# A two-layer graph network on one core: the last 200 nodes as two chunks of 120 and 80

**Profile.** How to read it: one execution, slowest core, us unless ns; L and a number is a source line. 1 busy time by engine, 2 the same in 40 slices (tenths; PEclk the granted TensorE clock), 3 DMA queues, 4 the chain that set the end, 5 groups by cost and what they waited for, 6 DMA issues and landing times.

```text
span 2225.5 us, 37644 instructions
## 1 busy us (share of the span) xinstructions
PE 1911.3 (86%) x9200; PEld 1567.8 (70%) x9200; DVE 1475.9 (66%) x3240; ACT 1314.1 (59%) x2684; POOL 1623.2 (73%) x1672
## 2 busy tenths in 40 slices
PE   5988888888888788888678899899899898998995
PEld 4867666667666676676566777777777777877774
DVE  5665665665665655656545777777777777777775
ACT  6766665666665665666445565565565656565652
POOL 7777777777777777777277777777777777777770
PEclk9999999999999999999789999999999999999996
DMA  8998999999899999999377777777777777777761
GB/s 271 347 316 294 309 300 294 310 302 314 299 300 312 300 294 312 307 304 312 117 225 214 212 233 223 224 226 219 227 228 222 221 235 215 232 223 225 226 205 42
DMA packets 347272, 567.03 MB, mean 255 GB/s; under 512 B 47994, under 2 KB 213494, under 8 KB 347206
## 3 DMA queue, kind: packets, MB, share of 16 engines
q1 hardware_dynamic: 266972, 347.29, 48.9%
q0 software_dynamic: 79872, 218.21, 31.8%
q10 hardware_dynamic: 362, 0.85, 0.1%
HBM read 499.67 MB, written 66.49 MB: 254 GB/s over the span
## 4 chain that ended last, share of the span: by engine, by line
POOL 48%; issue 17%; DMA 17%; PE 10%; DVE 5%; ACT 2%; DVEq 1%; ACTq 0%; POOLq 0%
POOL m_all L410 48%; DMA m_all<-in_x,src_p 8%; DMA m_all<-y_scratch,src_u 7%; PE bank L770 4%; PE bank L795 2%; DVE bank L1074 1%; DVE m_all L1062 1%; PE bank L684 1%; ACT m_all L542 1%; DMA win_i<-in_dst 1%; PE bank L742 1%; PE bank L724 1%; DVE m_lo L1079 0%; PE bank L752 0%; DVEq L1033 0%
## 5 line engine op out<-in xcount | busy, mean ns | idle before, releaser
L410 POOL DMA_INDIRECT m_all<-y_scratch,src_u x832 | 804.9, 967 | 293.7 <-issue 230.7
L410 POOL DMA_INDIRECT m_all<-in_x,src_p x816 | 801.1, 982 | 248.6 <-issue 229.8
L828 PE MATMUL bank<-w1m_sb,e_all 128*128 128x256 f32 x2080 | 548.3, 405 | 75.4 <-DVE m_lo L1079 70.5
L770 PE MATMUL bank<-m_all,sel 128*128 128x257 f32 x1664 | 463.3, 403 | 142.6 <-ACT m_all L542 141.5
L1062 DVE TENSOR_TENSOR m_all<-bank,m_all 128x512 f32<-128x512 f32 x416 | 286.2, 691 | 322.8 <-DMA m_all<-in_x,src_p 289.0
L828 PEld LDWEIGHTS bank<-w1m_sb,e_all 128*128 128x128 f32 x2080 | 392.2, 200 | 145.8 <-DVE m_lo L1079 63.2
L770 PEld LDWEIGHTS bank<-m_all,sel 128*128 128x128 f32 x1664 | 305.4, 195 | 266.6 <-ACT m_all L542 159.8
L569 ACT ACTIVATE m_hi<-bank 128x512 fp32r<-128x512 f32 x416 | 248.3, 597 | 392.8 <-DVE bank L1074 385.3
L542 ACT ACTIVATE m_all<-m_all 128x512 f32<-128x512 f32 x416 | 261.8, 629 | 351.1 <-DVE m_all L1062 350.2
L1074 DVE TENSOR_TENSOR bank<-bank,m_all 128x512 f32<-128x512 f32 x416 | 290.3, 698 | 249.7 <-DMA m_all<-y_scratch,src_u 217.5
L795 PE MATMUL bank<-w1m_sb,ez 128*128 128x256 f32 x1248 | 334.3, 392 | 6.0 <-issue 5.7
(11 more groups left out here) (129 smaller groups left out, 1955.3 us busy)
## 6 DMA issues: line engine op xcount, KB each, us to landing
e_all<-in_edge SPq DMA_DIRECT2D x416, 256.0 KB, 5.2
e_all<-in_edgeT SPq DMA_DIRECT2D x208, 256.0 KB, 3.7
ez<-in_edgeT SPq DMA_DIRECT2D x104, 384.0 KB, 4.6
z_scratch<-zc SPq DMA_DIRECT2D x104, 384.0 KB, 6.1
e_all<-z_scratch SPq DMA_DIRECT2D x104, 256.0 KB, 3.9
e_all<-in_edgeT SPq DMA_DIRECT2D x104, 128.0 KB
e_all<-z_scratch SPq DMA_DIRECT2D x104, 128.0 KB
m_all<-y_scratch,src_u POOLq DMA_INDIRECT x832, 3.7
```

The source lines that it names most:

```text
L410: pool.indirect_dma_start(out=m_sb[n % ROUND][:, t, :], out_offset=None, in_=table, in_offset=bass.IndirectOffsetOnAxis(ap=sources(g, u), ...
L770: return pe.matmul(psum[:, 0:D + 1], selection[:, u, :].bitcast(F32), m_all[:, slot, u % 2, 0:D + 1], start=(u == 0), stop=(u == TILES - 1 ...
L828: last = pe.matmul(z_bank(s)[:, t * D:(t + 1) * D], eT_sb[s % ERING][:, k, t * P:(t + 1) * P], w1m_sb[:, k, :], start=(k == 0), stop=(k == ...
```

**Starting point.**

| | before |
|---|---|
| median of 3 runs | 2229.15 us |
| profiled execution, its time / its span | 2227.26 / 2225.5 us |
| mean granted clock of TensorE | 0.957 of full speed |
| PE, POOL, DVE, ACT busy | 86%, 73%, 66%, 59% of the span |
| POOL idle ahead of its first gather of layer 1 | 40.44 us |

**Computes.**

```python
# layer 0
agg  = segment_sum(relu(x[src] + edge_attr), dst)
h    = x + (x + agg)
f    = bn2(h + gelu(bn1(h) @ W1.T + b1) @ W2.T + b2)
x1   = layernorm(x + f)
# layer 1
m    = gelu((x1[src] + edge_attr) @ W1m + b1m) @ W2m + b2m
agg  = segment_sum(m, dst) / max(degree, 1)
u    = gelu(agg @ W1u + b1u) @ W2u + b2u
out  = layernorm(x1 + layer_norm(x1 + u, gamma, beta))
```

**Modification.** The last 200 nodes become two chunks, R of 120 nodes and R+1 of 80, of one block each. Their starts are set in sub-steps after the last edge: 0 and 4 in layer 0 (`END_A`), 3 and 7 in layer 1 (`END_B`). Chunk R needs the sums of all groups but the last, chunk R+1 those of all groups. Their tiles lie in message slots that are free by then, their small statistics tiles are their own, and each has two PSUM banks of its own, so they wait for no other chunk's buffers and the two halves of layer 1's first product go to two banks. The transposed inputs of the 200 nodes are loaded once, early, into the place of `w2u_sb`, and `w2u` is loaded between the layers instead of at the start. In layer 1 the sums of the last two groups are turned and added at other sub-steps: before, three groups later (M+4 and M+8, added one sub-step on), now at M+1 and M+5 (added at M+2 and M+6). The second normalisation's root of the last three chunks is taken at offsets 25 and 26 by itself; before, a chunk's was taken together with the first root of the next chunk.

```diff
-    C = -(-N // CHUNK)
+    R = N // CHUNK
+    ROUNDS = R + 1
+    left = N - R * CHUNK
+    C = R + 2
-    chunks = [(c * CHUNK, min(CHUNK, N - c * CHUNK)) for c in range(C)]
-    need = [min(G, PER_ROUND * (c + 1) + 1) for c in range(C)]
+    chunks = [(c * CHUNK, CHUNK) for c in range(R)] + [(R * CHUNK, left - ENDING), (N - ENDING, ENDING)]
+    need = [PER_ROUND * (c + 1) + 1 for c in range(R)] + [G - 1, G]
+ENDING = 80
+END_A, END_B = (0, 4), (3, 7)
+    def due(at, offset, i, s, starts=()):
+        q, r = divmod(at + offset, ROUND)
+        found = [i - q] if r == s and (not known(i) or 0 <= i - q < R) else []
+        return found + [R + e for e, start in enumerate(starts) if known(i) and M + start + offset == i * ROUND + s]
 ...
         def node_bank(c, i):
-            return bank[(4 if known(c) and c == C - 1 else 2) + i]
+            return bank[(4 + 2 * (c - R) if ending(c) else 2) + i]
+        def v_bank(c, half):
+            return bank[4 + 2 * (c - R) + half if ending(c) else 3]
 ...
# TensorE, layer 1
-                if j == 0 and (not known(i) or 0 <= PER_ROUND * before[0] + before[1] < G):
+                if j == 0 and (not known(i) or 0 <= PER_ROUND * before[0] + before[1] < G - 2):
                     turn_group(G, *before)
+                if j == 1 and known(i) and G - 2 <= PER_ROUND * i + q - 2 < G:
+                    turn_group(G, *divmod(PER_ROUND * i + q - 2, PER_ROUND))
                 node_b(i, s)
 ...
# VectorE, layer 1
-                if j == 1 and (not known(i) or 0 <= PER_ROUND * before[0] + before[1] < G):
+                if j == 1 and (not known(i) or 0 <= PER_ROUND * before[0] + before[1] < G - 2):
                     accumulate_group(G, *before, KD)
+                if j == 2 and known(i) and G - 2 <= PER_ROUND * i + q - 2 < G:
+                    accumulate_group(G, *divmod(PER_ROUND * i + q - 2, PER_ROUND), KD)
                 node_b(i, s)
 ...
+                for offset, first in ((25, True), (26, False)):
+                    for c in due(B_AT, offset, i, s, END_B):
+                        if known(c) and c >= R - 1:
+                            (rows, blocks), (dev, n), m = rows_of(c), dev_b(c), small(c)
+                            for k, step in enumerate(deviation(m, rows, first, slice(blocks, 2 * blocks))):
+                                chain(step, dev, n + (18 if first else 24) + k)
+                            if not first:
+                                if c < R:
+                                    dve.wait_ge(b_o, c)
+                                negative_mean(m, rows, slice(blocks, 2 * blocks)).then_inc(b_nb, 1)
```

More of the change, by code:

```diff
@@ L183, in build @@
         nb_n = sb("nb_n", [P, BLK])
+        small_n = Small(st_n, mv_n, ve_n, rs_n, nt_n, nb_n)
+        some, some_x = sb("some", [1, CHUNK], F32R), sb("some_x", [1, left], F32R)
+        small_x = [Small(sb(f"st_x{e}", [P, 1, 6]), sb(f"mv_x{e}", [P, 2, 2]), sb(f"ve_x{e}", [P, 2]),
+                         sb(f"rs_x{e}", [P, 2]), sb(f"nt_x{e}", [P, 2]), sb(f"nb_x{e}", [P, 1])) for e in range(2)]
         node = sb("node", [P, 11, 2 * D])
@@ L199, in build, with message_slot, message_rows, tiles_a @@
         xa_l, xb_l = by_node(9), by_node(10)
+        nodes_a = Tiles_a(xt_n, h_n, xc_n, f_n, g_n, u_n, x1_n, x1T_n, y_n, xa_n, xb_n)
+        nodes_b = Tiles_b(q_n, g2_n, r_n, s_n, o_n, xa_l, xb_l, some)
+        def message_slot(e, i):
+            return m_all[:, 6 * e + i, :, 0:chunks[R + e][1]]
+        def message_rows(e, i, half):
+            return m_all[:, 6 * e + i, half:half + 1, 0:D]
+        def tiles_a(c):
+            if not ending(c):
+                return nodes_a
+            e = c - R
+            n0 = chunks[c][0] - R * CHUNK
+            h, xc, f, u = (message_slot(e, i) for i in range(4))
+            return Tiles_a(xt_x[:, :, n0:n0 + chunks[c][1]], h, xc, f, f, u, message_rows(e, 4, 0), xc,
+                           message_rows(e, 4, 1), message_rows(e, 5, 0), message_rows(e, 5, 1))
+        def tiles_b(c):
+            if not ending(c):
+                return nodes_b
+            e = c - R
+            n0 = chunks[c][0] - R * CHUNK
+            g2 = m_all[:, 6 * e + 1:6 * e + 3, :, 0:chunks[c][1]]
+            return Tiles_b(message_slot(e, 0), g2, message_rows(e, 3, 0), message_rows(e, 3, 1), message_rows(e, 4, 0),
+                           message_rows(e, 4, 1), message_rows(e, 5, 0), some_x[:, n0:n0 + chunks[c][1]])
+        def small(c):
+            return small_x[c - R] if ending(c) else small_n
         flat = node[:].rearrange("p i n -> p (i n)")
@@ L361, in node_a @@
-                if (c := due(A_AT, 22, i, s)) is not None:
+                    sp.dma_start(node_rows(xa_dram, c), t.xa[0:rows, :, :]).then_inc(xab_out, 16)
+                    sp.dma_start(node_rows(xb_dram, c), t.xb[0:rows, :, :]).then_inc(xab_out, 16)
+                for c in due(A_AT, 22, i, s, END_A):
                     sp.wait_ge(a_yr, c + 1)
-                    sp.dma_start(node_rows(y_dram, c), y_n[0:chunks[c][1] // 2, :, :]).then_inc(y_out, 16)
+                    sp.dma_start(node_rows(y_dram, c), tiles_a(c).y[0:rows_of(c)[0], :, :]).then_inc(y_out, 16)
@@ L365, in node_b @@
             def node_b(i, s):
[L366 to L372, removed]
@@ L373, in node_b @@
-                if (c := due(B_AT, 35, i, s)) is not None:
-                    sp.wait_ge(b_o, c + 1)
-                    sp.dma_start(node_rows(out, c), o_n[0:chunks[c][1] // 2, :, :]).then_inc(o_out, 16)
+                for c in due(B_AT, 0, i, s):
+                    if c:
+                        sp.wait_ge(b_r, c)
+                    else:
+                        sp.wait_ge(xab_out, 32 * C)
+                    sp.dma_start(xa_l[0:rows_of(c)[0], :, :], node_rows(xa_dram, c)).then_inc(xa_in, 16)
@@ new lines, in node_b @@
+                for c in due(B_AT, 8, i, s):
+                    if c:
+                        sp.wait_ge(b_s, c)
+                    sp.dma_start(xb_l[0:rows_of(c)[0], :, :], node_rows(xb_dram, c)).then_inc(xb_in, 16)
+                for e, start in enumerate(END_B):
+                    if i * ROUND + s == M + start:
+                        c = R + e
+                        rows, t = rows_of(c)[0], tiles_b(c)
+                        sp.wait_ge(added, 2 * M - PAIRS)
+                        sp.dma_start(t.xa[0:rows, :, :], node_rows(xa_dram, c)).then_inc(xa_x_in[e], 16)
+                        sp.dma_start(t.xb[0:rows, :, :], node_rows(xb_dram, c)).then_inc(xb_x_in[e], 16)
@@ L499, in node_a @@
                         act.wait_ge(a_xab, 2 * c)
[L500 to L502 removed]
+                    for b in range(blocks):
+                        last = act.activation(t.x1[0:rows, b, :], node_bank(c, 1)[0:rows, b * D:(b + 1) * D], ACT.Identity,
+                                              bias=m.nb[0:rows, b:b + 1], scale=m.rs[0:rows, b:b + 1])
                     last.then_inc(a_x1, 1)
[L504 to L505 removed]
+                for c in due(A_AT, 17, i, s, END_A):
+                    w, t = span(c)[1], tiles_a(c)
                     act.wait_ge(a_x1T, c + 1)
@@ L528, in node_b @@
                         act.wait_ge(o_out, 16 * c)
-                    for b in range(BLK):
-                        last = act.activation(o_n[0:rows, b, :], s_n[0:rows, b, :], ACT.Identity,
-                                              bias=nb_n[0:rows, b:b + 1], scale=rs_n[0:rows, BLK + b:BLK + b + 1])
+                    for b in range(blocks):
+                        act_scale = m.rs[0:rows, blocks + b:blocks + b + 1]
+                        last = act.activation(t.o[0:rows, b, :], t.s[0:rows, b, :], ACT.Identity,
+                                              bias=m.nb[0:rows, b:b + 1], scale=act_scale)
                     last.then_inc(b_o, 1)
+                for c in due(B_AT, 27, i, s, END_B):
+                    if known(c) and c >= R - 1:
+                        normalised(c)
+                for c in due(B_AT, 33, i, s):
+                    if not (known(c) and c >= R - 1):
+                        normalised(c)
             def move_edges(i, s):
@@ L688, in node_a @@
             def node_a(i, s):
-                if (c := due(A_AT, 2, i, s)) is not None:
+                for c in due(A_AT, 2, i, s, END_A):
                     pe.wait_ge(a_f, c + 1)
-                    if known(c) and c == C - 1:
-                        pe.wait_ge(added, M)
+                    if ending(c):
+                        if c == R:
+                            pe.wait_ge(added, M)
+                        else:
+                            pe.wait_ge(z_kept, G)
                     elif later(c):
@@ L703, in node_a @@
+                for c in due(A_AT, 9, i, s, END_A):
+                    rows, blocks = rows_of(c)
                     pe.wait_ge(a_u, c + 1)
-                    if later(c) and not (known(c) and c == C - 1):
+                    if later(c):
                         pe.wait_ge(a_yr, c)
```

(100 more changed lines are left out.)

264 lines of the change are left out of this document (148 added, 116 removed).

**After the run.** The edit hardly moved the run time (+0.34%).

The change made the kernel 0.34% slower: 2238.74 us median of 30 runs against 2231.74 us for 30 runs of the kernel before, ratio 1.0034 with a 95% interval of 1.0023 to 1.0046. That is some 7.5 us.

A forecast was written before the change was run, and what follows sets the result against it. The prediction took the kernel to be bound mostly by GpSimd's gathers, which the change leaves alone. It summed 5 us less at the change of layers and 7 us more in the tail, on 2229.15, to 2231 us, range 2219 to 2240.

The forecast's parts named there:

- the 0.5% that was given 0.82: Whole kernel: a time within 0.5% of before, chance 0.82; faster by over 0.5% had 0.11, slower 0.07.
- TensorE's part: Tail, up to TensorE's last product: it ends about 2 us later than its 2210.95.
- The change of layers: Between the layers: chunks R and R+1 start about 8 and 4 us sooner, the first gather only 5 us sooner.
- TensorE's pause before the turn: Tail, ahead of chunk 24's product: TensorE stands still about 5 us, as the turn waits for ScalarE's copy.
- more and smaller matmuls at half clock: Tail, on TensorE: more, smaller matmuls at a half clock cost some 3 us.
- waits saved: Tail, between 2187 and 2205: separate banks and the earlier start save 5 to 6 us of waits.
- VectorE's work behind the last product: Tail: chunk 24's and R's second statistics and roots, 2.6 us each root, make 10.4 us about 16.
- The sum: Whole kernel: 5 us less and 7 us more, 2 us on 2229.15, near 2231 us.
- The strongest way to the other side: Turn's wait hidden, TensorE at full clock, VectorE doing other roots while waiting: 2214 us; faster by over 0.5%, 0.11.

The follow-up runs named there:

- second execution of the changed kernel: The changed kernel run once more with no edit; 2237.59 us, ratio 1.0029 (1.0012 to 1.0046).

**Why the prediction was right in its range and short in its sum.**

The main cause of the loss is the tail, where layer 1's last chunks are finished behind the last gather. With the new layer 1 alone, layer 0 being as before, the kernel took 12.9 us more (ratio 1.0058); with the new layer 0 alone it took 5.4 us less (0.9976). The whole was 7.5 us slower, and the two halves add up to it. In the tail two things cost time. TensorE stands still once for 4.9 us and then works at half clock for 20 us or more: with the instruction that waits moved behind the product, nothing else changed, the kernel took 10.7 us less (ratio 0.9986 instead of 1.0034). And VectorE has 8.1 us more to do behind TensorE's last product. The measured time lay in the stated range and within the 0.5% that was given 0.82, but the forecast was 2 us more and it came to 7.5; and the sum came as near as that because two errors in TensorE's part went against each other, as shown below.

**The change of layers, forecast 5 us sooner: right in time, too small for the pause.** The forecast took 8 and 4 us of earlier start and gave part of it back to three chunks that share VectorE. Counted from the last gather of layer 0, the two chunks started 10.2 and 4.7 us sooner than the one chunk before. The pause of the gathers fell from 40.44 to 31.45 us in the changed kernel, and with the new layer 0 alone to 34.33. In time the new layer 0 alone gave 5.4 us, with a 95% interval from 2.0 to 8.7.

**TensorE's pause before the turn, forecast 5 us: right in size, wrong in its cost.** The sums of the last group but one are turned ahead of the first product of chunk 24, the last whole chunk of 242 nodes, and the turn waits for a copy that ScalarE reaches late; the trace shows TensorE idle for 4.88 us. The forecast added this as 5 us of waiting, took some 3 us for more and smaller matmuls at half clock, and took off 5 to 6 us for waits saved, so the last product was to end 2 us later. Counted from the last edge add, it ended 33.7 us behind it before, and 35.6 to 44.4 us behind it in the four profiled executions that have the pause, 38.8 us on average: 5.1 us later. This is one of two terms that were too small. What it missed is the clock. TensorE was granted 0.50 in the first 20 us behind the last add in each of the four, and 0.50 for 40 us in the first; before the change it was 0.95 in the second 10 us. With five unused matmuls in the pause, the wait still in place, the same stretch took 26.7 us, at a clock of 0.90 and then 1.00, and the kernel took 2225.33 us where the changed kernel took 2237.59 us on the same chip (ratios 0.9982 and 1.0029). With the turn moved behind the product, so that there is no pause at all, it took 25.2 us. So with the wait in place the clock alone is worth some 12 us (38.8 against 26.7). The waiting still costs: with the pause filled, chunk 24's product started 5.3 us later than without the pause and the last product ended 1.5 us later, because the filling matmuls had brought full clock by 2 us behind the last add, where without them it came more than 7 us behind it. The forecast's parts came out as minus 8.5 us instead of minus 2 to 3 for all but the pause (33.7 against 25.2 us), and as some 13.6 us instead of 5 for the pause. That the two errors largely offset each other was luck; the second, the price of the pause, is the step that failed.

The Trainium skill, TensorE: Matmul & The Clock Gate, section "What's actually happening", says that the clock passes half or all of its pulses according to how busy TensorE has been recently. The trace agrees in that it was 0.50 behind the pause and 0.90 with the same pause filled. It doesn't bear the rule out in full: in the second 10 us behind the last add TensorE was busy for 9.54 us and the clock stayed 0.50. The same section says that the same kernel, at its start, runs a different number of matmuls at the low clock from run to run. In this kernel's tail it was alike: 44.4 us in one execution of the changed kernel and 37.5 us in the next, with the clock at 0.50 throughout in the one and back in part in the other.

**VectorE's work behind the last product, forecast 16 us to the last normalisation instead of 10.4: right in kind, too small.** The second term. From the end of TensorE's last product to the end of the span it took 14.65 us before and 22.8 us in four of the runs with the new tail and all its instructions, 8.1 us more where the forecast had some 6; to the last normalisation it was 20.1 us instead of the forecast 16 in the second execution of the changed kernel. VectorE takes its work in order, and the second roots of chunk 24 and of the 120 nodes stand between the last product and the last chunk's own chain, as do their statistics and scalings. The forecast counted two roots more, at 2.6 us each; the traces show three more, five instead of two. The one it missed is the first root of the 120 nodes. Before, chunk 24's second root and the last chunk's first shared one set of instructions, which takes no longer for four columns than for one or two. The second execution of the changed kernel has 63 root instructions behind the last product, the kernel before 26: 37 more at about 0.2 us, an estimate of 7.3 of the 8.1 us. That the root instructions are on the path was shown by leaving 18 of them out: the stretch fell to 19.0 us, 3.8 us for 18 instructions. For the statistics and scalings the traces show only that they stand there.

**The sum.** Forecast: 5 us less and 7 us more, on the 2229.15 us of three runs (the thirty runs gave 2231.74). Measured: 5.4 us less and 12.9 us more, of which the traces put 8.1 us on VectorE's order and 5.1 us on TensorE. The strongest way to the other side was nearly this kernel with its pause gone: had the turn's wait been hidden, TensorE's part would have been 8.5 us shorter than before and VectorE's 8.1 us longer; with the turn moved the tail took 47.9 us against 48.4, and the kernel 0.14% less than before (0.9964 to 1.0008, not clear of no difference). VectorE doing the other chunks' second roots while it waits for the last product, which that way also asked for, did not happen in any run.

What stays open: how long layer 1's gathers take from first to last differed by 11 us between the traces. It was 1057 and 1060 us in the two with the old layer 1 and 1062 to 1069 us in the six with the new one. The two were also executions 4.5 and 6.1 us faster than the medians of their kernels, so this can be the choice of executions or a small cost of the new layer 1; no run here separates the two. Why the clock stayed at half for 20 us and more behind the pause, with TensorE busy nearly all the time, is open as well: the runs show that it hangs on the pause, and not by what.

**What to carry to other kernels.**

Where engines take their work in order, look at what each moved instruction waits for and at what stands behind it: here a small turn, put ahead of a large product, waited for a copy that came 5 us later. Price a pause of TensorE by what runs behind it at half clock as well as by its own length, and if it can't be moved away, try filling it: five useless matmuls gave back some 10 us. And splitting the last work into chunks shortens the chain through TensorE (8.5 us here, without the pause) but multiplies VectorE's small steps, which take about 0.2 us each whether they have one column or four. In such a tail, count the steps in front of the last chunk first, and see which chunks' roots can share one set of instructions.

**What the runs showed of the hardware that was not expected.**

- Behind a pause of 4.8 to 5.0 us, at a clock that was already 0.50, TensorE stayed at 0.50 for another 20 us or more in four executions of four, nearly all of it busy (9.54 of 10 us in the second stretch, at 0.50). Without the pause, the same instructions had a clock of 1.00 from 10 us behind the last add until the last product.
- Matmuls whose result nobody uses count: with ten such instructions (3.78 us) the clock behind them was full, in spite of 1.30 us of waiting that was left, and the next product took 1.02 us instead of 1.90.
- The same kernel differed by 6.8 us from one profiled execution to the next in one stretch of its tail (44.36 and 37.54 us). The granted clock there was 0.50 throughout in the one, and 0.67 and 0.88 in the third and fourth 10 us of the other.
- VectorE's root instructions took 0.14 to 0.17 us each and came about 0.2 us apart, with 80x1 elements as with 121x4.
